# More chunks of a graph network counted densely: block shapes, row widths and slot costs of a sorted-edge aggregation

### What is the reference?

```python
edge_index = jnp.stack([src, dst])
x = _layernorm(x + L0(edge_index, edge_type_2, x, ...))      # tanh(segsum(sigmoid([x[src], rel[type]] @ att_w + att_b) * x[dst], src) @ W0.T + b0)
x = _layernorm(x + L1(x, src, dst, W, b))                    # agg = segment_sum(x[src], dst); where(deg > 0, agg, x) @ W.T + b
x = _layernorm(x + L2(x, edge_index, edge_weight))           # segment_sum(x[src] * w[:, None], dst)
x = _layernorm(x + L3(x, edge_index, edge_weight, edge_weight_n2))  # segment_sum(x[src] * (w * w2)[:, None], dst)
# dst = 12500 * u ** 2, sorted: low nodes have many edges, high nodes few
```

### What does the change do?

CD goes from 1400 to 1450. The rows and blocks of the chunks below 700 are cut anew (one chunk a block below 250, with 2 rows; 3 rows from 250 to 700), tail groups use one-hots of 32 or 48 columns, a six-row chunk is compared once over its whole width where it was compared in two halves, and the costs in the two slot tables are others. With that, a gather layer has 1422 blocks (1100 before), 1675 gathers (1725) and 335 slots (345). The rest moves buffers and bounds accordingly; some of those lines are left out.

```diff
@@ -43,7 +43,7 @@
 XW = F + 1
 C6 = 1350
-CD = 1400
+CD = 1450
 NT = (C - CD) // GC
 G0 = CD // GC
 D = 6
@@ -66,9 +66,10 @@
 IDXS = 4
-PARTS = [(0, 200, (5,), 4), (200, 300, (3, 2), 4), (300, 500, (2, 2, 1), 4), (500, 700, (1, 1, 1, 1, 1), 3),
+PARTS = [(0, 250, (1, 1, 1, 1, 1), 2), (250, 320, (2, 2, 1), 3), (320, 700, (1, 1, 1, 1, 1), 3),
          (700, 1050, (1, 1, 1, 1, 1), 4), (1050, C6, (1, 1, 1, 1, 1), 5),
          (C6, CD, (1, 1, 1, 1, 1), D)]
+TAILS = [(CD, 2250, None, 32), (2250, C, None, 48)]
 BLOCKS = [(g + sum(parts[:i]), k) for a, b, parts, _ in PARTS for g in range(a, b, GC) for i, k in enumerate(parts)]
 NBLK = len(BLOCKS)
 BLOCK_OF = [b for b, (_, k) in enumerate(BLOCKS) for _ in range(k)]
@@ -76,7 +77,7 @@
 def rows_of(c):
-    return next((d for _, b, _, d in PARTS if c < b), WD)
+    return next((d for _, b, _, d in PARTS + TAILS if c < b))
 ROWS_OF = [rows_of(c) for c, _ in BLOCKS]
@@ -162,7 +163,7 @@
 BLOCK_END, ZONE_END = trailing_slots(
-    [max(0.17 * k * d, 0.12 * k * d + 0.14 * d + 0.2) for (_, k), d in zip(BLOCKS, ROWS_OF)], 1.5)
+    [k * (0.2 + 0.105 * d) + 0.105 * d + 0.13 for (_, k), d in zip(BLOCKS, ROWS_OF)], 0.8)
 QD, QT = 170, 45
@@ -177,7 +178,7 @@
 NU = -(-T // 4)
 BLOCK0_END, ZONE0_END = slots(SEG_OF0, [0.13 * k * d + 0.24 * d for (_, k), d in zip(BLOCKS[:NB0], ROWS_OF)],
-                              2.4, NU, NT0, 8)
+                              1.3, NU, NT0, 8)
 def gathered(l, n):
...
@@ -537,7 +537,7 @@
             sp.wait_ge(keyrow_w, 16)
             sp.wait_ge(rows_done, 1)
             sp.wait_ge(xb_zero, 2)
-            cols = Row(sp, "sp_c", cols_i, N - WD, 4)
+            cols = Row(sp, "sp_c", cols_i, lambda n: N - rows_of(CD + n * GC), 4)
             chunk_bases = Row(sp, "sp_k", cbase_i, N - D)
             bases = Row(sp, "sp_s", bases0_i, N - WD)
             for n in range(NT0):
@@ -554,7 +554,7 @@
                         at = chunk_bases.value(n * GC + k)
                         sp.dma_start(xw[n % 2][0:kw, k * F:(k + 1) * F], x[ds(at, kw), :]).then_inc(xw_in[n % 2], 16)
                 else:
-                    sp.dma_start(xw[n % 2][:, 0:F], x[ds(cols.value(g - G0), WD), :]).then_inc(xw_in[n % 2], 16)
+                    sp.dma_start(xw[n % 2][0:kw, 0:F], x[ds(cols.value(g - G0), kw), :]).then_inc(xw_in[n % 2], 16)
                 if n == 2:
                     for k, w in enumerate((w1_c, w12_c)):
                         sp.wait_ge(ev[0], evacuated(4 * per_list)[0])
...
@@ -718,8 +718,8 @@
             pool.wait_ge(ld_dst, 32)
             pool.wait_ge(ld_st, 64)
             for k in range(NTAB):
-                pool.dma_start(tables[k].rearrange("r f -> (r f)").rearrange("(p a b) -> p a b", p=P, a=16),
-                               zeros.unsqueeze(1).to_broadcast([P, 16, ROWS * F // P // 16])).then_inc(scat[k], 16)
+                pool.dma_start(tables[k].rearrange("r f -> (r f)").rearrange("(p a b) -> p a b", p=P, a=32),
+                               zeros.unsqueeze(1).to_broadcast([P, 32, ROWS * F // P // 32])).then_inc(scat[k], 16)
             for n in range(NT0):
                 pool.wait_ge(msg_done, n + 1)
@@ -1059,7 +1059,7 @@
                     pe.wait_ge(msg_done, n)
                 pe.wait_ge(xw_in[n % 2], xw_loads(n))
                 for k in range(GC):
-                    rhs = xw[n % 2][:, 0:F] if kw == WD else xw[n % 2][0:kw, k * F:(k + 1) * F]
+                    rhs = xw[n % 2][0:kw, 0:F] if G00 + n >= G0 else xw[n % 2][0:kw, k * F:(k + 1) * F]
                     last = pe.matmul(ps_m[:, k * F:(k + 1) * F], bts[0:kw, k * P:(k + 1) * P], rhs, start=True, stop=True)
                 last.then_inc(m_done, 1)
@@ -1188,12 +1188,13 @@
                     pe.wait_ge(oh_done[l], n + 1)
                     if n >= 2:
                         pe.wait_ge(acc_add[l], n - 1)
+                    wide = rows_of(CD + n * GC)
                     for k in range(0, GC, 2 if l else 1):
                         some = min(2 if l else 1, GC - k)
                         o = (n % R) * GW + k * (F if l else XW)
-                        q = (n % OHR) * OW + k * WD
+                        q = (n % OHR) * OW + k * wide
                         m = max(some * F, M)
-                        last = pe.matmul(ps_w[n % 2][0:m, 0:some * WD], gbuf[:, o:o + m], ohr[:, q:q + some * WD],
+                        last = pe.matmul(ps_w[n % 2][0:m, 0:some * wide], gbuf[:, o:o + m], ohr[:, q:q + some * wide],
                                          start=(k == 0), stop=(k + some == GC), skip_group_check=True)
                     last.then_inc(agg_done[l], 1)
                 fixup(l, M)
@@ -1251,6 +1252,7 @@
             v.memset(dinfo[:, :], 0)
+            v.memset(offs0_i, 0)
             link(v.memset(ginfo[:, :], 0))
             v.wait_ge(ld_dst, 32)
             d1 = r_dst.bitcast(I32).rearrange("q (t e) -> q t e", t=CQ)
@@ -1301,7 +1303,10 @@
             link(v.tensor_copy(cm_f, cm_i))
             per_block(bmin, cm_f, least)
             link(v.tensor_reduce(gmin, cm_f[:, CD:C].rearrange("o (g k) -> o g k", k=GC), AX.X, ALU.min))
-            link(v.tensor_scalar(gmin, gmin, float(N - WD), None, ALU.min))
+            for a, z, _, rows in TAILS:
+                some = gmin[:, (a - CD) // GC:(z - CD) // GC]
+                ins = v.tensor_scalar(some, some, float(N - rows), None, ALU.min)
+            link(ins)
             spread_bases(bmin, segb, sbase, SEGS)
             spread_bases(bmin[:, 0:NB0], segb0, sbase0, SEGS0)
             link(v.tensor_tensor(boff, bmin, segb, ALU.subtract))
...
@@ -1460,11 +1464,12 @@
                     v.wait_ge(cleared0, s_ * NU)
                 rows = ROWS_OF[b]
                 at = win_t[:, :, :, ds(offs0.value(b), rows)]
-                if b:
-                    v.wait_ge(d0_add, b)
                 v.wait_ge(blk0_sum, b + 1)
                 new = ps_pair[b % 2].rearrange("p (t c) -> p t c", t=2)[:, :, 0:rows * T]
-                v.tensor_tensor(at, at, new.rearrange("p t (s d) -> p t s d", s=T), ALU.add).then_inc(d0_add, 1)
+                ins = v.tensor_tensor(at, at, new.rearrange("p t (s d) -> p t s d", s=T), ALU.add)
+                if b:
+                    ins._wait_ge(d0_add, b)
+                ins.then_inc(d0_add, 1)
             def key_add(u):
                 s_, i = u // NU, u % NU
@@ -1511,7 +1516,6 @@
                 if n == G0 - G00 + 1:
                     for lo, hi in dense_runs(C0, CD, 3 * T // 2):
                         dense_keys(lo, hi, stat[:, :])
-                    link(v.tensor_scalar(kd_half[:, :], kd[:, C6:CD], -float(DX // 2), None, ALU.add))
                     v.sem_inc(keys_done, 1)
                 if n > 6:
                     hot = hots0_up_to(hot, BLOCK0_END[n])
@@ -1616,7 +1620,7 @@
             dense_s = [d.rearrange("p (s d) -> p s d", s=T) for d in dense]
             dense_h = [d.rearrange("p (h s d) -> p h s d", h=2, s=T // 2) for d in dense]
             offs = Row(v, "dve_o", offs_i, WC - D, 4)
-            cols = Row(v, "dve_c", cols_i, N - WD, 4)
+            cols = Row(v, "dve_c", cols_i, lambda n: N - rows_of(CD + n * GC), 4)
             bases = Row(v, "dve_s", bases_i, N - WC, 4)
             v.reg_mov(fix.n, 0)
@@ -1666,7 +1670,7 @@
                 def tail_oh(n):
                     q = (n % OHR) * OW
-                    return ohr[:, q:q + OW].rearrange("p (k d) -> p k d", k=GC)
+                    return ohr[:, q:q + GC * rows_of(CD + n * GC)].rearrange("p (k d) -> p k d", k=GC)
                 def tail_hots(n, l=l):
                     if n >= OHR:
@@ -1674,8 +1678,9 @@
                     q, c = n // QT, n % QT * GC
                     if c == 0:
                         v.wait_ge(tl_in[q % 2], lists_in(NQT, l, q))
-                    v.tensor_tensor(tail_oh(n), iota_p[:, 0:WD].unsqueeze(1).to_broadcast([P, GC, WD]),
-                                    bc(dst_q[q % 2][:, c:c + GC], GC, WD),
+                    wide = rows_of(CD + n * GC)
+                    v.tensor_tensor(tail_oh(n), iota_p[:, 0:wide].unsqueeze(1).to_broadcast([P, GC, wide]),
+                                    bc(dst_q[q % 2][:, c:c + GC], GC, wide),
                                     ALU.is_equal).then_inc(oh_plain if l else oh_done[l], 1)
                 def tail_weights(n, l=l):
@@ -1683,7 +1688,7 @@
                         return
                     q, c = n // QT, n % QT * GC
                     v.wait_ge(oh_plain, (l - 1) * NT + n + 1)
-                    v.tensor_tensor(tail_oh(n), tail_oh(n), bc(wt_q[q % 2][:, c:c + GC], GC, WD),
+                    v.tensor_tensor(tail_oh(n), tail_oh(n), bc(wt_q[q % 2][:, c:c + GC], GC, rows_of(CD + n * GC)),
                                     ALU.mult).then_inc(oh_done[l], 1)
                 def block_hots(b, l=l, blk_l=blk_l):
@@ -1696,10 +1701,8 @@
                         v.wait_ge(dl_in[q % 2], lists_in(NQD, l, q))
                     if c >= C6:
```

(52 more changed lines are left out.)

### Where does the old version spend its time?

One profiled execution on the slowest core, in us unless ns is written; L12 is line 12 of the kernel. 1 busy time (PEld: TensorE's weight loads), 2 busy tenths in 40 slices (PEclk: granted clock), 3 DMA queues, 4 the chain that ended last, 5 costly groups with the idle time before them and its releaser, 6 DMA issues. The chain is left out here.

```text
span 10665.4 us, 146984 instructions
## 1 busy us (share of the span) xinstructions
PE 8239.5 (77%) x41161; PEld 5534.8 (52%) x41162; DVE 7953.8 (75%) x19923; ACT 5860.8 (55%) x13187; POOL 8009.1 (75%) x7169
## 2 busy tenths in 40 slices
PE   3887888888888745666666689888888799888887
PEld 2444444444444433555555556655556556555556
DVE  7777777777777657665555499988887699888776
ACT  3766555555555435444433278755554587655553
POOL 4788778888888857777777667777777677777775
PEclk7877777777777757777788789999999899999998
DMA  6433333343333341111111111111111111111111
GB/s 157 48 36 37 36 35 39 38 39 38 39 39 39 38 96 29 29 29 28 29 28 28 29 33 29 30 29 29 29 28 27 38 29 29 29 29 29 27 28 33
DMA packets 651809, 397.35 MB, mean 37 GB/s; under 512 B 456994, under 2 KB 563748, under 8 KB 649745
## 3 DMA queue, kind: packets, MB, share of 16 engines
q0 software_dynamic: 445920, 252.47, 19.4%
q1 hardware_dynamic: 201276, 132.08, 4.9%
q10 hardware_dynamic: 3814, 3.37, 0.2%
HBM read 283.23 MB, written 104.16 MB: 36 GB/s over the span
## 5 line engine op out<-in xcount | busy, mean ns | idle before, releaser
L809 POOL DMA_INDIRECT mem<-xt,mem x5175 | 4900.5, 947 | 1651.2 <-issue 1567.3
L730 POOL DMA_INDIRECT table<-mem,idx x1925 | 2998.3, 1558 | 748.6 <-issue 560.9
L1156 PE MATMUL ps<-mem 128*128 128x392 f32 (+5 forms) x6750 | 2609.3, 502 | 157.4 <-DVE mem L1723 70.8
L951 ACT ACTIVATE mem<-iota_f,mem 128x128 f32<-128x128 f32 x4200 | 1319.5, 390 | 2051.8 <-PE ps L1156 1943.3
L1723 DVE TENSOR_TENSOR mem<-mem,ps 128x392 f32 (+3 forms) x3300 | 1915.9, 581 | 461.0 <-PE ps L1156 422.4
L1706 DVE TENSOR_SCALAR mem<-ps,mem 128x392 f32<-128x392 int16 (+5 forms) x4050 | 2173.3, 556 | 0.0
L1196 PE MATMUL ps<-mem 128*65 128x64 f32 (+2 forms) x7590 | 1010.9, 273 | 1349.9 <-DMA mem<-xt,mem 1348.5
L1196 PEld LDWEIGHTS ps<-mem 128*65 128x65 f32 (+2 forms) x7590 | 816.4, 174 | 1884.2 <-DMA mem<-xt,mem 1751.7
L1156 PEld LDWEIGHTS ps<-mem 128*128 128x128 f32 (+1 forms) x6750 | 1112.1, 178 | 745.8 <-issue 352.2
L930 ACT COPY mem<-zero_c 128x564 f32<-128x564 f32 x1260 | 894.9, 732 | 670.0 <-PE ps L1174 341.8
L1014 PE MATMUL ps<-mem 128*128 128x392 bf16 (+2 forms) x2400 | 789.2, 462 | 500.5 <-DVE mem L1467 394.1
(11 more groups left out here) (186 smaller groups left out, 9445.3 us busy)
## 6 DMA issues: line engine op xcount, KB each, us to landing
mem<-xt,mem POOLq DMA_INDIRECT x5175, 2.4
mem<-key_rows SPq DMA_DIRECT2D x385, 160.0 KB, 3.3
table<-mem,idx POOLq DMA_INDIRECT x1925, 3.2
table<-mem POOLq DMA_DIRECT2D x3, 6304.0 KB, 61.4
mem<-table SPq DMA_DIRECT2D x42, 448.0 KB, 5.2
xt<-xs SPq DMA_DIRECT2D x9, 896.0 KB
mem<-in_x_dram SPq DMA_DIRECT2D x415, 16.0 KB, 2.1
w_d<-mem SPq DMA_DIRECT2D x2, 1562.5 KB, 7.7
```

The source lines that it names most:

```text
L730: pool.indirect_dma_start(out=tables[i % NTAB][:, :], out_offset=bass.IndirectOffsetOnAxis(ap=idx[:, i % (IDXS * GC):i % (IDXS * GC) + 1], ...
L809: pool.indirect_dma_start(out=gbuf[:, o:o + F], out_offset=None, in_=xt[l][:, :], in_offset=bass.IndirectOffsetOnAxis(ap=src_q[q % 2].bitc ...
L951: ins = act.activation(lo_d[:, k * P:(k + 1) * P], iota_f[:, 0:P], ACT.Abs, bias=nslo_q[q % 2][:, c + k:c + k + 1])
L1156: last = pe.matmul(ps_d[b % PSD][:, 0:w], lo_l[:, r * P:(r + 1) * P], blk_l[:, r * DT:r * DT + w], start=(k == 0), stop=(k == parts - 1))
```

### How fast was the old version?

| | before |
|---|---|
| median of 3 executions | 10662.61 us (10654.64 to 10670.87) |
| the profiled execution's own time | 10667.16 us |
| its span in the trace | 10665.4 us |
| granted TensorE clock, mean share of full speed | 0.843 |
| PE busy | 8239.5 us (77%), 41161 instructions |
| DVE busy | 7953.8 us (75%), 19923 instructions |
| ACT busy | 5860.8 us (55%), 13187 instructions |
| POOL busy | 8009.1 us (75%), 7169 instructions |
| mean busy share of the DMA engines in the first 3750 us and in the gather layers | about 0.4, about 0.15 |

### What was expected?

The prediction took GpSimd's issue of indirect gathers to bound the three gather layers. Its sum was 10663 - 187 (fewer gathers) - 5 (first stage) = 10471 us; it predicted 10472 us, between 10425 and 10535.

### Faster or slower?

The kernel now needs 1.4% less time.

The changed kernel takes 10504.49 us (median of 4, 10500.37 to 10505.52) where the kernel before took 10663.31 us beside it: a ratio of 0.9855 with a 95% interval of 0.9843 to 0.9867, or 159 us less. That is inside the range of the prediction and 32 us above its centre.

A forecast was written before the change was run, and what follows sets the result against it.

The forecast's parts named there:

- 3 x 50 x 1.244 = 187 us, if nothing else becomes the limit: Three gather layers: 50 gathers fewer in each, at GpSimd's 1.244 us a gather, save 187 us.
- The new slot costs spread it more evenly, so GpSimd should stay the limit: Gather layers: VectorE's reduced load is spread more evenly over slots, so GpSimd still sets the pace; no separate saving.
- as forecast (40 to 60): Weighted gather layers: each asks 40 to 60 us less of VectorE.
- GpSimd gets through 199 to 201 gathers in nearly every 250 us: Gather layers: GpSimd holds this pace both where VectorE is busy 246 of 250 us and where it is busy 202.
- I put this stage at 5 us less, give or take 45: First stage, 1925 scatters kept: costs and gains of one-chunk blocks leave it 5 us shorter, give or take 45.
- one-chunk blocks now come from the first chunk on, which costs: First stage: early one-chunk blocks cost time, fewer to a slot give some back; no separate size, net 5 us less.
- If TensorE and ScalarE can't pass them, 34 stretches of zones lose some 6 us each: First stage: over five zones a slot, priced 1.3, lose about 205 us; time near 10690 us; slower given 0.03.

### Why was the prediction right in direction and 32 us too low?

The main cause of the gain is that GpSimd issues 50 indirect gathers fewer in each of the three gather layers, at 1.244 us each. With the number of densely counted chunks alone put back from 1450 to 1400 (and the border between the two tail widths moved by 50 chunks), the kernel took 10687 us and not 10504, and each gather layer was 61 to 62 us longer; 50 x 1.244 is 62.

**"3 x 50 x 1.244 = 187 us, if nothing else becomes the limit."** Right. In layer 1 the difference before and after was 62.1 us. Nothing else became the limit, although each layer got 322 blocks more and TensorE was busy for up to 233 us and VectorE for up to 235 us of 250.

**"The new slot costs spread it more evenly, so GpSimd should stay the limit."** Right, with VectorE's load 51 and 53 us lower in the two layers with weights, as forecast (40 to 60), but what the spreading gives was left out of the sum. The prediction took it that GpSimd gets through 199 to 201 gathers in nearly every 250 us also where VectorE is busiest. It had read that in a stretch that begins 320 us into layer 3. In the stretch ahead of it, and in that at the start of layer 2, only 186 went, 14 or 15 fewer than the 200 or 201, which is 17 to 19 us. VectorE was busy 98% and TensorE 95 to 96% of these stretches, and GpSimd waited 21 us a layer for buffers of gathered rows, which TensorE frees late when its products come late. With the slot costs of the gather layers alone put back, the waits returned (28.8 us at the start of layer 2) and these two layers grew by 21.6 and 23.1 us. The term that failed is this one, 0 in the sum and 42 us measured.

**"I put this stage at 5 us less, give or take 45."** Wrong, and this is the larger miss: the first stage, which scatters messages, became 63 us longer. The mechanism was named ("one-chunk blocks now come from the first chunk on, which costs") and mis-sized. The runs take the loss apart (a slot is the work of the other engines laid beside five scatters; a zone is a step that turns finished counts into sums):

- The block shapes cost 77 us. With the blocks and rows below chunk 500 alone put back, the last scatter started 76.9 us earlier and the kernel took 10424.9 us, 80 us less than the change, with gather layers of the same length.
- The clearing of the tables in 32 pieces and not 16, which the prediction didn't mention, cost 19 us: put alone into the kernel before, it made the third scatter wait 22.9 us, the last one start 19.1 us later, and the kernel 23 us slower.
- What is left, 63 - 77 - 19 = -33 us, is a gain by the slot prices and the rest of the change, with the old shapes. That one is worked out as a remainder. That the price of a zone at 1.3 helps is measured with the new shapes: at 2.4 the stage is 74 us longer. It then ends 118 us behind that of the kernel before with the 32 pieces (last scatters at 3913.1 and 3794.9 us), so the shapes seem to cost more at the old price, and the terms needn't add up.

Why the shapes cost so much is best seen in one slot of the changed kernel. These are the rows of TensorE between two slots' messages, from its timeline (start, length, line, operation, number, and the idle time before):

```profile
304.21 0.48 PE L1014 MATMUL ps<-mem 128*128 128x196 bf16 x2 [0.22 <-DVE mem L1469]
304.92 0.49 PE L1014 MATMUL ps<-mem 128*128 128x196 bf16 x2 [0.22 <-DVE mem L1469]
305.62 0.49 PE L1014 MATMUL ps<-mem 128*128 128x196 bf16 x2 [0.22 <-DVE mem L1469]
306.04 2.39 PE L1063 MATMUL ps<-mem 5*128 5x64 f32 x10
308.36 0.69 PE L1046 MATMUL ps<-mem 128*5 128x128 bf16 x5
308.99 0.83 PE L1014 MATMUL ps<-mem 128*128 128x196 bf16 x4
310.43 0.48 PE L1014 MATMUL ps<-mem 128*128 128x196 bf16 x2 [0.61 <-DVE mem L1469]
...
316.31 2.39 PE L1063 MATMUL ps<-mem 5*128 5x64 f32 x10
```

And these are some of VectorE's additions in the same slot:

```profile
306.32 0.57 DVE L1469 TENSOR_TENSOR mem<-mem,ps 128x392 f32 x1
...
309.71 0.57 DVE L1469 TENSOR_TENSOR mem<-mem,ps 128x392 f32 x1 [0.77 <-PE ps L1014]
...
312.33 0.58 DVE L1469 TENSOR_TENSOR mem<-mem,ps 128x392 f32 x1 [1.12 <-PE ps L1014]
...
316.59 0.93 DVE L1469 TENSOR_TENSOR mem<-mem,ps 128x392 f32 x1
```

The slot takes 10.27 us (306.04 to 316.31 on TensorE, 306.32 to 316.59 on VectorE), while five scatters want 5 x 1.85 = 9.2 us. VectorE's share of it has four parts:

- Nine blocks of one chunk, each of two products, one addition and one comparison, 6.4 us. With two PSUM buffers the products of a block wait for the addition of the block two before it, and the whole goes at 0.70 to 0.71 us a block; VectorE works without a gap, and TensorE is idle for 0.22 us of it.
- The keys of the slot, 1.9 us.
- A wait of 0.8 us for the first product behind the slot's messages.
- An idle time of 1.1 us before the addition at 312.33. The row names TensorE, but the product that this addition takes had ended 1.4 us before (310.43 and 0.48 us). The kernel loads the offsets of eight blocks (where in the window each block's counts are added) at once into VectorE's registers, and the records of the trace have such a load from 310.33 us, 1.84 us long. Such a gap stands before every eighth addition of the stretch from 210 to 450 us, 1.17 us on average.

So the blocks' pace and the keys alone, 8.3 us, would fit into 9.2; with the wait and the offsets they don't. From 210 to 450 us there are 25 such loads, where the kernel before had 8 and the changed kernel with the old shapes 6: their blocks hold up to five chunks, and one load serves eight blocks. An estimate from these rows for a slot of b blocks is 0.71 b + 1.9 + 0.8 + 1.17 b / 8 us: 10.8 us for 9.5 blocks, 9.0 for 7.3 (less than the scatters need) and 13.8 for 13. Measured from the scatters in this stretch it was 10.9 us with nine or ten blocks to a slot, 9.2 with seven or eight, and 13.5 with 13. No run changes the loads alone, so what fewer of them would give back isn't shown. Nor is why 40 of the 201 additions in this stretch took 0.85 to 1.1 us and not 0.57. Blocks of five chunks asked for one addition of about 1.0 us for each five chunks, where five single ones ask for 5 x 0.57.

Spreading the same blocks at seven or eight to a slot brought this stretch back to the full pace, 130 scatters and not 110 in 240 us, but won only 19 us in all, since later slots got the work.

The clock has a part in it that no run takes out. TensorE, which idles in each block, was granted 0.50 of its clock from 210 to 450 us, that is 1.2 of 2.4 GHz, where the kernel before had 0.88 on average; ten message products took 2.39 us, and 1.32 us in slots of the kernel before with the full clock. The Trainium skill, TensorE: Matmul & The Clock Gate, Part 1, says that the clock has just these two levels and follows how busy the engine has been; the clock records of these traces hold only 0.5 and 1.0. By an estimate from these rows the message and row products would take 1.3 us less at the full clock, so that the wait of 0.8 us behind them would go, and this slot would still need 9.5 us for scatters that want 9.2. With seven or eight blocks to a slot the clock stayed at 0.50 and the scatters ran at full pace all the same. So the low clock alone doesn't hold them up; what crowded slots would take at the full clock wasn't run.

**"If TensorE and ScalarE can't pass them, 34 stretches of zones lose some 6 us each."** It didn't happen. With the price of a zone back at 2.4, and so fewer zones to a slot, the first stage got longer and not shorter.

So the sum was -187 - 5 = -192 us; measured in the two traces are -187 (fewer gathers), -42 (waits gone) and +63 (first stage), together -166, and -159 between the medians. That the total came out only 32 us off is in part luck: two misses, of -42 and +68 us, partly covered each other.

### What carries over to other kernels?

Where one engine issues at a fixed pace, a change that takes issues away is worth their number times that pace. Test beside it whether the tables that lay the other engines' work into its slots still fit, stage by stage: here the same block shapes were harmless in the gather layers and cost 77 us in the first stage. A stage that shares a constant with the one that is tuned has to be costed by its own rows: count what each slot asks of the engines that work in lockstep, with the loads of registers that no busy share counts, and compare it with the slot's length. A wait that the busiest stretch shows is a term of the sum when the change thins that stretch out, so look at every stretch and not at one of them. And a change of a DMA's piece size, however small it looks, is a term too when something waits for its end.

### What did the runs show of the hardware?

- Three tables of 6.3 MB were cleared from SBUF in pieces of half the length (1576 and not 3152 bytes, worked out from the shapes). The DMA records of the traces show these as packets of 6304 bytes, 264 ns each on average, in the kernel before, and of 4728 bytes, 280 ns each, in the same kernel with the smaller pieces (252 ns in the changed one): a quarter fewer bytes, and about the same time. All traffic fell from about 400 to between 230 and 330 GB/s meanwhile, and two saves of 1.56 MB beside it landed after 15.6 and not 7.7 us (median). The Trainium skill, DMA: Bandwidth & Descriptors, Why small descriptors are slow, gives a fixed overhead of some 3 cycles a packet, which by my estimate from its figures is 3% more if each piece is a packet, and 0.5% for packets of the recorded sizes. The time for each byte rose by 41% by the records (27% in the changed kernel). That is many times the page's figure, so the measurement decides, and what causes it stays open.
- A gather of 128 rows of 256 bytes costs GpSimd 1.244 us (0.94 and 0.30 of issue), and a scatter with addition 1.85 us (1.54 and 0.30). These are the medians in all eight traces, as long as no buffer was missing; single scatters took up to 8 us.
- A load of eight offsets into VectorE's registers took 1.84 us in the records and left VectorE idle for 1.17 us on average (0.7 to 2.0, 25 loads of the changed kernel from 210 to 450 us), in the slot shown although its next operand was ready.
